# Sorting and scattering a graph's edge list in three column parts instead of one list

**Trace summary.** How to read it: one execution, slowest core, us unless ns; L and a number is a source line. 1 busy time by engine, 2 the same in 40 slices (tenths; PEclk the granted TensorE clock), 3 DMA queues, 4 the chain that set the end, 5 groups by cost and what they waited for, 6 DMA issues and landing times.

```text
span 3497.7 us, 33851 instructions
## 1 busy us (share of the span) xinstructions
PE 2214.2 (63%) x11465; PEld 1209.5 (35%) x11465; DVE 1935.8 (55%) x2665; ACT 403.5 (12%) x757; POOL 1678.8 (48%) x1718
## 2 busy tenths in 40 slices
PE   0011103888668766154585749589876999989288
PEld 0011102444534333022233324344432444444266
DVE  7988896555467756153260623416145355563765
ACT  0000001444001000000000000000000111120032
POOL 0000006777777777777777777777771000000253
PEclk9975556999889888577787979799987999999589
DMA  9920002222552211203133233324423444332121
GB/s 402 426 93 0 0 0 87 64 68 64 180 169 86 76 39 41 70 8 95 43 111 120 73 109 84 119 63 144 132 56 127 129 142 134 105 120 83 35 65 49
DMA packets 329084, 350.95 MB, mean 100 GB/s; under 512 B 66209, under 2 KB 314785, under 8 KB 322050
## 3 DMA queue, kind: packets, MB, share of 16 engines
q1 hardware_dynamic: 255620, 247.67, 22.6%
q10 hardware_dynamic: 18158, 91.36, 6.3%
q0 software_dynamic: 55184, 10.35, 2.0%
HBM read 222.06 MB, written 127.15 MB: 100 GB/s over the span
## 4 chain that ended last, share of the span: by engine, by line
POOL 45%; PE 20%; DVE 17%; issue 16%; DMA 1%; ACT 0%; DVEq 0%; POOLq 0%; SPq 0%; ACTq 0%
POOL A L531 45%; PE ps L1467 8%; PE ps L1400 6%; DVE arena L866 6%; DVE arena L868 5%; PE ps L1540 2%; PE ps L1529 2%; PE ps L1300 2%; DVE mean L1086 1%; DMA arena<-in_dst 1%; PE ps L1508 1%; DVE acc L1135 0%; PE ps L1436 0%; DMA A<-cnt,addr 0%; DVE arena L882 0%
## 5 line engine op out<-in xcount | busy, mean ns | idle before, releaser
L531 POOL DMA_INDIRECT A<-cnt,addr x1612 | 1575.4, 977 | 1056.4 <-DVE cnt L944 537.1
L1400 PE MATMUL ps<-arena,zs 128*128 128x448 f16 x2744 | 546.9, 363 | 398.0 <-DMA arena<-A 398.0
L1400 PEld LDWEIGHTS ps<-arena,zs 128*128 128x128 f16 x2744 | 273.7, 100 | 666.2 <-issue 310.4
L1086 DVE TENSOR_REDUCE mean<-arena 128x448 f32<-128x3136 f16 x84 | 462.4, 5505 | 2.9
L1300 PE MATMUL ps<-ident,arena 128*128 128x128 f32 x256 | 57.2, 414 | 441.4 <-DVEq L908 364.6
L1423 PE MATMUL ps<-arena 128*128 128x448 f16 x1680 | 318.9, 352 | 0.0
L1135 DVE SCALAR_TENSOR_TENSOR acc<-ps,wts,acc 128x256 f32<-128x256 f32 x392 | 189.6, 484 | 212.5 <-PE ps L1467 200.2
L549 POOL IOTA arena<- 128x49 f32 x1 | 0.2, 181 | 592.9 <-PE ps L1467 592.9
L1467 PE MATMUL ps<-gws,zT 128*128 128x512 f16 x1176 | 281.5, 395 | 0.0
L1086 DVE TENSOR_REDUCE inv<-arena 128x448 f32<-128x3136 f16 x14 | 77.3, 5520 | 366.8 <-DMA arena<-A 366.5
L1467 PE MATMUL ps<-gws,aggT 128*128 128x512 f16 x1176 | 265.3, 379 | 2.3 <-DVE aggT L1121 2.3
(11 more groups left out here) (234 smaller groups left out, 2123.9 us busy)
## 6 DMA issues: line engine op xcount, KB each, us to landing
arena<-A SPq DMA_DIRECT2D x196, 784.0 KB, 5.6
A<-zs ACTq DMA_DIRECT2D x49, 1568.0 KB, 32.6
A<-cnt,addr POOLq DMA_INDIRECT x1612, 2.1
z_in<-zd SPq DMA_DIRECT2D x98, 128.0 KB, 5.0
arena<-in_x SPq DMA_DIRECT2D x49, 128.0 KB, 2.2
zd<-arena SPq DMA_DIRECT2D x49, 128.0 KB, 1.7
xTd<-arena SPq DMA_DIRECT2D x49, 128.0 KB, 1.7
zd<-zn ACTq DMA_DIRECT2D x49, 128.0 KB, 1.7
```

The source lines that it names most:

```text
L531: nc.gpsimd.indirect_dma_start(A, bass.IndirectOffsetOnAxis(ap=addr[:, at:at + 1], axis=0), cnt16[:, at:at + 1], None).then_inc(arrived, 16)
L1086: nc.vector.reduce_sum(of_u, a_ring[:, u, :, :].rearrange("p c r -> p r c"), AX).then_inc(a_counted, 1)
L1400: last = nc.tensor.matmul(ps_agg[b][half][:, 0:HR], zs[:, ct, part_, half * P:(half + 1) * P], a_ring[:, u, cc, :], start=(ct == us[0] * T ...
```

**Starting point.**

| what | value |
|---|---|
| time, median of three runs | 3498.47 us (3490.48 to 3499.7) |
| the profiled execution's own time | 3499.76 us |
| its span in the trace | 3497.7 us |
| busy: TensorE (PE), VectorE (DVE), GpSimd (POOL) | 2214.2, 1935.8, 1678.8 us |
| chain that ended last: the scatter's line L531 | 45% of the span |
| mean granted TensorE clock | 0.833 |

**Reference program.**

```python
N, D, K, L = 6250, 256, 4, 2
xn = layernorm(x)
z = xn
for l in range(L):
    weights = softmax(z @ envW[l] + envb[l])
    agg = segment_sum(z[dst], src, N) / max(segment_sum(1, src, N), 1)   # mean over the edges
    combined = concatenate([agg, z], -1)
    z = relu(einsum('nk,nko->no', weights, einsum('nd,kdo->nko', combined, W[l]) + z[:, None, :]))
x = x + z + mix(xn)          # k, v normalised per head, q (k^T v) / N, output projection
x = x + ffn(layernorm(x))    # top half of the nodes by a router weight
```

**Patch.** The 1,650 columns of the edge load (125 rows) are sorted as three lists: `PARTS` gives for each the cut (padded width, first column, columns, place in the list). The first list has 512 columns (from column 1,024), the second 114 padded to 128 (from 1,536), the third 1,024 (from 0). Each part has its own network, of 16, 14 and 17 bits (136, 105 and 153 stages), with 14 transposes and two more for the lists. GpSimd scatters the first part with plain writes (500 DMAs), and the second (112) and third (1,000) with `compute_op=add`, since a cell may have been written by an earlier part. Before each part it waits until all that was sent before has landed. It keeps three turns in flight rather than two, a turn of the last part being 8 DMAs; `landed` and `bound` follow the last part alone. The code of the sync, tensor and scalar engines loops over the parts in the same way.

```diff
-F = 2048
-F_ACT = 3 * F // 4
-BITS, ROW_BITS = 18, 11
+PART_BITS = 7
 EP = 125
 EC = E // EP
 CB = 13
 NODE = (1 << CB) - 1
 KEY_BASE = 0x40000000
 KEY_PAD = 0x44000000
-EW_BITS = 7
-EW = -(-EC // (1 << EW_BITS)) << EW_BITS
+PARTS = [(512, 1024, 512, 0), (128, 1536, EC - 1536, 512), (1024, 0, 1024, 640)]
+WMAX = max(w for w, _, _, _ in PARTS)
+LISTS = sum(w for w, _, _, _ in PARTS)
+ROWS_OF = [-(-EP * n // w) for w, _, n, _ in PARTS]
+LAST_W = PARTS[-1][0]
+TURNS = ROWS_OF[-1]
 SPARE = 7168
-A_ROWS = SPARE + (1 << (BITS - CB))
-TURN = F // P
-TURNS = E // F
-LAST = -(-(E - TURNS * F) // P)
+A_ROWS = SPARE + (P * WMAX >> CB)
+def row_bits(w):
+    return w.bit_length() - 1
+def act_share(w):
+    return 3 * w // 4 if w >= 4 * P else 0
...
+TURN_OVERS = 2 * PART_BITS + 2
...
-            pool.wait_ge(lists_ready, 2)
-            def turn(q, n, arrived):
-                for m in range(n):
-                    at = m * P + q
-                    nc.gpsimd.indirect_dma_start(A, bass.IndirectOffsetOnAxis(ap=addr[:, at:at + 1], axis=0),
-                                                 cnt16[:, at:at + 1], None).then_inc(arrived, 16)
-            for q in range(TURNS):
-                if q >= 2:
-                    pool.wait_ge(scat[q % 2], 16 * TURN * (q // 2))
-                    pool.sem_inc(landed, 1)
-                turn(q, TURN, scat[q % 2])
-            pool.wait_ge(scat[0], 16 * TURN * (TURNS // 2))
-            pool.sem_inc(landed, 1)
-            turn(TURNS, LAST, scat[2])
-            pool.wait_ge(scat[1], 16 * TURN * (TURNS // 2))
-            pool.sem_inc(landed, 1)
-            pool.wait_ge(scat[2], 16 * LAST)
+            sent = [0, 0, 0]
+            def scatter(i, q, arrived):
+                w, _, _, at = PARTS[i]
+                for m in range(w // P):
+                    col = at + m * P + q
+                    nc.gpsimd.indirect_dma_start(A, bass.IndirectOffsetOnAxis(ap=addr[:, col:col + 1], axis=0),
+                                                 cnt16[:, col:col + 1], None,
+                                                 compute_op=ALU.bypass if i == 0 else ALU.add).then_inc(scat[arrived], 16)
+                    sent[arrived] += 16
+            for i, (w, _, _, _) in enumerate(PARTS):
+                pool.wait_ge(lists_ready, 2 * i + 2)
+                for s in range(3):
+                    ge(pool, scat[s], sent[s])
+                last = i == len(PARTS) - 1
+                per = 1 if last else 2 * WMAX // w
+                for turn in range(-(-ROWS_OF[i] // per)):
+                    s = turn % 3
+                    if turn >= 3:
+                        pool.wait_ge(scat[s], sent[s])
+                        if last:
+                            pool.sem_inc(landed, 1)
+                    for q in range(turn * per, min((turn + 1) * per, ROWS_OF[i])):
+                        scatter(i, q, s)
+            for turn in range(TURNS - 3, TURNS):
+                pool.wait_ge(scat[turn % 3], sent[turn % 3])
+                pool.sem_inc(landed, 1)
...
+            for i, (w, _, _, at) in enumerate(PARTS):
+                cut = act_share(w)
+                if not cut:
+                    continue
+                into = [keys[1 - a] for a in home_at_turns(w)] + [run, cnt16[:, at:at + w]]
+                for n, turned_over in enumerate(into):
+                    act.wait_ge(tposed, 2 * (TURN_OVERS * i + n) + 1)
+                    nc.scalar.copy(turned_over[:, 0:cut], ps_for_act[:, 0:cut]).then_inc(act_copied, 1)
...
+            act_turns = [0]
+            def sort_part(i):
+                w, lo, n, at = PARTS[i]
+                rb = row_bits(w)
+                cut = act_share(w)
+                halves = (slice(0, w // 2), slice(w // 2, w))
+                a = [first_home(w)]
+                turned = [TURN_OVERS * i]
+                def hand_over():
+                    nc.vector.sem_inc(order_out, 1)
+                def exchange(d, handed_over=False):
+                    in_halves = handed_over and w >= 2 * P
+                    for q in halves if in_halves else (slice(0, w),):
+                        s = keys[a[0]][:, q].rearrange("p (n two d) -> p n two d", two=2, d=d)
+                        t = keys[1 - a[0]][:, q].rearrange("p (n two d) -> p n two d", two=2, d=d)
+                        nc.vector.tensor_tensor(t[:, :, 0, :], s[:, :, 0, :], s[:, :, 1, :], ALU.min).then_inc(step, 1)
+                        k_n[0] += 1
+                        link(nc.vector.tensor_tensor(t[:, :, 1, :], s[:, :, 0, :], s[:, :, 1, :], ALU.max))
+                        if in_halves:
+                            hand_over()
+                    if handed_over and not in_halves:
+                        nc.vector.sem_inc(order_out, 2)
+                    a[0] = 1 - a[0]
+                def turned_over(into):
+                    turned[0] += 1
+                    dve.wait_ge(tposed, 2 * turned[0])
+                    link(nc.vector.tensor_copy(into[:, cut:w], ps_for_dve[:, 0:w - cut]))
+                    if cut:
+                        act_turns[0] += 1
+                        dve.wait_ge(act_copied, act_turns[0])
+                link(nc.vector.memset(I(keys[a[0]][:, 0:w]), KEY_PAD))
+                link(nc.vector.tensor_tensor(I(keys[a[0]][0:EP, 0:n]), dst_in[0:EP, lo:lo + n], src_in[0:EP, lo:lo + n],
+                                             ALU.bitwise_or))
+                v = keys[a[0]][:, 0:w].rearrange("p (n four) -> p n four", four=4)
+                link(nc.vector.tensor_scalar(v[:, :, 2:4], v[:, :, 2:4], -1.0, None, ALU.mult))
+                for k in range(1, rb + PART_BITS + 1):
+                    if k > rb:
+                        for half in (0, 1):
+                            turned_over(keys[1 - a[0]])
+                            a[0] = 1 - a[0]
+                            if half == 0:
+                                for b in range(k - rb - 1, -1, -1):
+                                    exchange(1 << b, handed_over=(b == 0))
+                    for b in range(min(k, rb) - 1, -1, -1):
+                        exchange(1 << b)
+                    K = keys[a[0]][:, 0:w]
+                    if k < rb - 1:
+                        v = K.rearrange("p (n q) -> p n q", q=1 << (k + 2))[:, :, (1 << k):(3 << k)]
+                        link(nc.vector.tensor_scalar(v, v, -1.0, None, ALU.mult))
+                    elif k == rb - 1:
+                        nc.vector.tensor_scalar(K[:, halves[0]], K[:, halves[0]], sgn[:, 0:1], None, ALU.mult).then_inc(step, 1)
+                        k_n[0] += 1
+                        link(nc.vector.tensor_scalar(K[:, halves[1]], K[:, halves[1]], sgn[:, 8:9], None, ALU.mult))
+                    elif k < rb + PART_BITS:
+                        b = k - rb + 1
+                        for q in halves:
+                            link(nc.vector.tensor_scalar(K[:, q], K[:, q], sgn[:, b:b + 1], None, ALU.mult))
+                            hand_over()
+                assert a[0] == 0
+                K, starts = keys[0][:, 0:w], keys[1][:, 0:w]
+                nc.vector.sem_inc(sorted_s, 1)
+                link(nc.vector.tensor_tensor(same[:, 0:w - 1], K[:, 0:w - 1], K[:, 1:w], ALU.is_equal))
+                link(nc.vector.tensor_tensor(run[:, 1:w], K[:, 0:w - 1], K[:, 1:w], ALU.not_equal))
+                dve.wait_ge(carry_s, 32 * (i + 1))
+                link(nc.vector.tensor_tensor(same[:, w - 1:w], K[:, w - 1:w], edge_next, ALU.is_equal))
+                link(nc.vector.tensor_tensor(run[:, 0:1], K[:, 0:1], edge_prev, ALU.not_equal))
+                if i == 0:
+                    dve.wait_ge(consts, 3 + len(PARTS))
+                link(nc.vector.tensor_tensor(run[:, 0:w], run[:, 0:w], pos[i], ALU.mult))
+                link(nc.vector.tensor_tensor_scan(starts, run[:, 0:w], run[:, 0:w], 0.0, ALU.max, ALU.max))
+                nc.vector.sem_inc(sorted_s, 1)
+                link(nc.vector.copy_predicated(I(K), same[:, 0:w], spare[:, 0:w]))
+                nc.vector.sem_inc(order_out, 2)
+                dve.wait_ge(carried, 2 * i + 1)
+                link(nc.vector.tensor_tensor_scan(cexcl[0:1, 1:P + 1], ps_carry[0:1, 0:P], zeros_row[0:1, :], 0.0,
+                                                  ALU.max, ALU.max))
+                nc.vector.sem_inc(sorted_s, 1)
+                turned_over(run)
+                link(nc.vector.tensor_scalar(tmp[:, 0:w], I(run[:, 0:w]), NODE, CB, ALU.bitwise_and, ALU.logical_shift_left))
+                link(nc.vector.tensor_scalar(same[:, 0:w], I(run[:, 0:w]), CB, NODE, ALU.logical_shift_right, ALU.bitwise_and))
+                nc.vector.tensor_tensor(addr[:, at:at + w], tmp[:, 0:w], same[:, 0:w], ALU.bitwise_or).then_inc(lists_ready, 1)
+                dve.wait_ge(carried, 2 * i + 2)
+                link(nc.vector.tensor_copy(carry, ps_carry[:, P:P + 1]))
+                link(nc.vector.scalar_tensor_tensor(starts, starts, carry, pos[i], ALU.max, ALU.subtract))
```

(171 more changed lines are left out.)

**Predicted.** The kernel was taken as bound by GpSimd's issue of the scatter, with TensorE becoming the limit after the change. Half 13 beginning near 2,532 us instead of 2,653.2 saves some 120 us, giving 3,382 us, between 3,335 and 3,530 us.

**After the run.** Slower: a run takes 11.2% more time than it did.

The changed kernel took 3887.22 us (median of four runs, 3886.14 to 3890.15), the one before 3498.64 us in the same comparison: a ratio of 1.1118, 95% interval 1.1098 to 1.1137, so 389 us slower. The forecast was 3,382 us.

The account below looks back on a forecast made before the run.

Parts of the forecast that it names:

- the price of the scatter: GpSimd's issue of the scatter: 0.977 us busy plus 0.32 us of issue, together 1.30 us, for each of 1,612 indirect DMAs.
- the strongest way to the other side: Scatter: an adding DMA costs 0.3 us more, delaying half 6 by about 185 us, 3,565 us; slower by over 0.3%: 0.23.
- the forecast gained 120 us: Layer 0 on TensorE: half 13 begins near 2,532 us instead of 2,653.2, saving some 120 us; layer 1 moves up equally.
- the early list: Sort of the 512-wide part: with turn-overs, list and edge load, ready near 205 us, as the zeroing of A ends.
- a sum of VectorE's stages: Sort of the 512-wide part: 0.42 us per operation on 256 elements, 136 stages of two, some 110 us.
- The number of issues: GpSimd's scatter: the change keeps the 1,612 issues but starts the first 500 after a short sort.
- the start of the third part behind the first two: Scatter: 612 issues take 800 us, so the third part begins near 1,012 us, its sort done near 580 us.
- TensorE as the limit once the scatter is early enough: Layer 0 on TensorE: rows for half 6 in near 1,690 us, then halves 6 to 12 take about 840 us.

**Why the forecast was wrong.**

**The main cause: an adding DMA costs GpSimd 0.57 to 0.59 us more than a plain one.** The step that failed is the price of the scatter: the forecast took all 1,612 issues at the 1.30 us that plain writes cost before, so its sum put the add at nothing. In the changed kernel 1,112 of them add; each takes 1.55 us busy and 1.86 us from start to start, where a plain one takes 0.97 and 1.27. With plain writes in every part and nothing else changed the kernel took 3462.7 us instead of 3887.2, so the adds are worth 424.5 us. In the kernel before, with its one list scattered by adds, the time rose by 918 us for 1,612 adds. The dearer kind of DMA alone turns a gain into a loss.

The forecast had named this as the strongest way to the other side, with 0.3 us per add and 3,565 us. The mechanism was right; the price, which came from no row, was half the true one, and only the adds ahead of half 6 were counted. Layer 0 works through the matrix in 14 halves of 448 columns, 0 to 13, and each waits until the scatter is far enough. Half 6 began 364 us later than with plain writes (2,122.1 against 1,757.7 us): the 623 adds issued by then, at 0.59 us, are 368 us. Half 13 began 430 us later (3,041.7 against 2,611.9), because the scatter stays the limit behind half 6 too. Between these two starts 489 more adds were issued, at 1.86 us each 910 us, and with plain writes TensorE needed 854 us for the same halves. At 0.3 us more per add the 489 would have come to about 780 us (an estimate, 489 x 1.6), and TensorE would have been the limit, as the forecast had it. Nothing in the profile before showed an add, so a bound on its price had to be wide. A break-even was at hand: the forecast gained 120 us and had some 610 adds ahead of half 6, so 0.2 us per add was enough to lose it. The range ended at 3,530 us, below even the forecast's own rival.

**The second miss: the early list was not ready at 205 us.** The forecast had the first list ready near 205 us from a sum of VectorE's stages. The stages were priced well: the two operations of one took 0.79 us from start to start, so 136 stages are 108 us, against 110 in the sum. What it left out is who shares the turn-over, the transposing of the keys through TensorE and PSUM, which VectorE reached at 77 us. ScalarE copies three quarters of each transposed block, and it issues the zeroing DMAs and two small ones first, until 174 us. Before, the first copy was wanted only at 199 us, and this cost nothing; the short list asks for it at 77 us, and VectorE stood 98 us. With VectorE making its own copies, and the adds kept, the scatter began at 213 us rather than 285, and the kernel took 3812.8 us rather than 3887.2: 74.4 us. Most of the rest of the 98 us came back as a wait of 21.9 us, instead of 1.9, for two small DMAs issued while the zeroing still filled the DMA engines.

**What held.** The number of issues (1,612), the start of the third part behind the first two, and TensorE as the limit once the scatter is early enough. With both costs taken out the kernel took 3388.3 us, against 3,382 forecast, and 0.9695 of the kernel before; half 6 began at 1,681 us (1,690 forecast) and half 13 at 2,536 (2,532). That it is so close is luck in part: the scatter began 8 us late and was 9 us early at half 6, and TensorE took 13 us longer from there to half 13. Of the time above that, 74.5 us go to ScalarE (3462.7 - 3388.3) and 424.5 to the adds (3887.2 - 3462.7). These and the 6 us between 3,388 and 3,382 are the whole miss of 505 us. The two costs add up: the wait for ScalarE was worth 74.4 us with adds and 74.5 us with plain writes, since in both it moved the start of half 6, by 77 us.

**What the early start does not buy.** Even with both costs gone half 6 begins later than in the kernel before (1,681 against 1,617.6 us), although the scatter begins 329 us sooner (213.4 against 542.4 us): the first two lists, 612 issues, must be out in full before the rows for any half are complete. The gain is made at the end. Before, half 13 waited for the last issue, which started at 2,636 us; with both costs gone the last one starts at 2,302 us and TensorE is the limit.

**What is not settled.** Why the adding DMA takes GpSimd longer. The packets of GpSimd's queue are a hint: with all issues plain 55,184 / 1,612 = 34.2 per DMA, with all adding 235,728 / 1,612 = 146.2, for the same 10.35 MB. The difference is 112, or seven for each of 16 DMA engines, which would fit eight cells in one packet for a plain write and one packet per cell for an add. The changed kernel fits the same two counts: 500 plain DMAs at 34.233 and 1,112 adding ones at 146.233 give its 179,728 packets. That is a reading of counts; no run here varied the number of cells. The Trainium skill, page "DMA: Bandwidth & Descriptors", section "SWDGE vs HWDGE vs iDMA", says that accumulation during a DMA is to be had only from GpSimd, and that GpSimd computes the descriptors in software. All adds here were issued by GpSimd, and the trace agrees with a cost that is paid there and not in the queue: 1.61 us busy for the first add, with nothing in flight ahead of it. The page gives no price for it.

**What to carry to other kernels.**

When a change replaces an instruction of a long serial stream by a variant of it, price the variant on its own before summing: here 1,112 issues at 0.58 us more outweighed a start that came 257 us sooner. If nothing in the profile shows the variant, work out the break-even price and let the range reach past it; a rival that is named belongs inside the range. When a stage is moved forward in time, list what each engine that takes part in it is issuing at the new moment, the queues of DMA issues in front of it included.

**What the runs showed of the hardware.**

- An indirect DMA of 128 two-byte cells took GpSimd 0.97 us as a plain write and 1.55 us as an add, whether the cells were fresh or not and whether other engines worked or not. With all 1,612 as adds in the kernel before, the median time from issue to landing went from 2.1 to 3.0 us and the queue's share of the 16 DMA engines from 2.0% to 15.7% of the span. GpSimd was never seen waiting for a landing in that run, and once, for 3.8 us, in the changed kernel, so the limit is the issue.
- ScalarE's 49 zeroing DMAs kept it issuing for 157.5 us, and two more for 12 us. Its next instruction began only at 174.2 us, and the profile counts none of that time as busy.
- While the zeroing filled the 16 DMA engines (busy share 1.00 from 180 to 190 us), the issue of a small DMA held SyncE for 18.83 us; the same issue with the engines idle took 0.80 us.
